# Who makes the one-hots of the first group: VectorE, or ScalarE by a rectified distance

### What does this kernel compute?

```python
deg = jax.ops.segment_sum(jnp.ones_like(col, dtype=x.dtype), col, num_segments=N)
deg_inv_sqrt = jnp.where(deg > 0, jax.lax.rsqrt(jnp.maximum(deg, 1e-12)), 0.0)
norm = deg_inv_sqrt[row] * deg_inv_sqrt[col]

def gcn_layer(h, W, b):
    h = h @ W
    msg = norm[:, None] * h[row]
    agg = jax.ops.segment_sum(msg, col, num_segments=N)
    return agg + b
h = jax.nn.relu(gcn_layer(x, W1, b1))
h = jax.nn.relu(gcn_layer(h, W2, b2))
return gcn_layer(h, W3, b3)
```

### What does the change do?

ScalarE makes the `hot_low` of group 0 of every window (two tiles of six), in a buffer of its own with a half for every other window; VectorE makes all `hot_key` and the `hot_low` of groups 1 and 2. ScalarE computes |key - column| for each tile and then 1 minus that, rectified, for both tiles at once; this is 1 where column and key agree and 0 elsewhere. It does so for the next window, before it waits for the finished bank of the present one. `near_low` is F32 in place of BF16, `win_row_g` lies in the ring's memory, and two key arrays are cut to the columns that are used.

```diff
-        near_low = [sb(f"near_low{v}", [P, DEPTH], BF16, conv) for v in range(2)]
+        near_low = [sb(f"near_low{v}", [P, DEPTH], F32, conv) for v in range(2)]
+        act_low = sb("act_low", [P, 2, GROUP, P], BF16, conv)
...
-            for s in (s_tail_free, s_near, *s_full_free, *s_agg_free, *s_lin, *s_lin_free,
+            for s in (s_tail_free, s_low, *s_full_free, *s_agg_free, *s_lin, *s_lin_free,
                       s_g3_free, s_accd):
...
                             pe.wait_ge(s_hot, w * (2 * BASE // GROUP) + at + 1)
+                            if a == 0:
+                                pe.wait_ge(s_low, w * 2 + c + v + 2)
+                                pe.sem_inc(s_settled_pe, 1)
                             for k in range(GROUP):
-                                mm = count(at % 2 * GROUP + k, a == 0 and k == 0)
+                                slot = at % 2 * GROUP + k
+                                mm = count(act_low[:, v, k, :] if a == 0 else hot_low[:, slot, :], slot,
+                                           a == 0 and k == 0)
                             mm.then_inc(s_hot_free, 1)
...
+            def low_hots(w, v, c):
+
+                act.wait_ge(s_near, w * 2 + c + v + 1)
+                act.wait_ge(s_hot_free, w * (2 * BASE // GROUP) + v * (BASE // GROUP) + 1)
+                act.sem_inc(s_settled_act, 1)
+                here = act_low[:, v % 2, :, :]
+                for k in range(GROUP):
+                    act.activation(act_low[:, v % 2, k, :], iota_low[:], ACT.Abs, bias=near_low[v % 2][:, k:k + 1], scale=-1.0)
+                act.drain()
+                act.activation(here, here, ACT.Relu, bias=one_col[:], scale=-1.0).then_inc(s_low, 1)
+
+            def first_lows(c):
+
+                low_hots(act.snap(wins, min_val=0, max_val=MANY), 0, c)
+
+            def keep_counts(lo, hi, c):
 
                 with act.Fori(lo, hi) as i:
                     w = act.snap(wins, min_val=0, max_val=MANY)
                     for v in range(2):
+                        low_hots(w, v + 1, c)
                         act.wait_ge(s_full[v], w + 1)
+                        act.sem_inc(s_settled_act, 1)
...
+            def key_hot(slot, v, k):
+
+                return dve.tensor_scalar(hot_key[:, slot, :].rearrange("p (a d) -> p a d", a=NG), iota_key[:],
+                                         near_key[v][:, k], None, ALU.is_equal)
+
+            def low_hot(slot, v, k):
+
                 return dve.tensor_scalar(hot_low[:, slot, :], iota_low[:], near_low[v][:, k], None, ALU.is_equal)
 
-            def one_hot_plane():
-                near(0, 0)
-                dve.drain()
+            def one_hot_plane(c):
+                w = dve.snap(windows, min_val=0, max_val=MANY)
+                dve.wait_ge(s_low, w * 2 + c + 1)
+                dve.sem_inc(s_settled_dve, 1)
+                near(0, 0).then_inc(s_near, 1)
                 with dve.Fori(0, NWIN // 2) as i:
                     w = dve.snap(windows, min_val=0, max_val=MANY)
                     for v in range(2):
 
-                        dve.wait_ge(s_near, w * 2 + v + 1)
+                        dve.wait_ge(s_near, w * 2 + c + v + 1)
+                        dve.sem_inc(s_settled_dve, 1)
                         for a in range(BASE // GROUP):
                             at = v * (BASE // GROUP) + a
 
                             dve.wait_ge(s_hot_free, w * (2 * BASE // GROUP) + at + 1)
                             for k in range(GROUP):
-                                hot_row = one_hot(at % 2 * GROUP + k, v, slice(a * GROUP + k, a * GROUP + k + 1))
+                                tile = slice(a * GROUP + k, a * GROUP + k + 1)
+                                hot_row = key_hot(at % 2 * GROUP + k, v, tile)
+                                if a:
+                                    hot_row = low_hot(at % 2 * GROUP + k, v, tile)
                             hot_row.then_inc(s_hot, 1)
                             if a == 1:
 
                                 dve.wait_ge(s_hot, w * (2 * BASE // GROUP) + at)
+                                dve.wait_ge(s_low, w * 2 + c + v + 1)
+                                dve.sem_inc(s_settled_dve, 1)
                                 near(i * 2 + v + 1, 1 - v).then_inc(s_near, 1)
                         n = dve.value_load(win_count[0:1, bass.ds(i * 2 + v, 1)], min_val=1, max_val=DEPTH)
```

More of the change, by code:

```diff
@@ L130, in gnn_kernel @@
         counts = sb("counts", [P, NG * DPAD + DTAIL], F16, conv)
-        edge_key = sb("edge_key", [P, EG * P], F32, conv)
-        edge_low = sb("edge_low", [P, EG * P], BF16, conv)
+        edge_key = sb("edge_key", [P, NB + DEPTH], F32, conv)
+        edge_low = sb("edge_low", [P, NB + DEPTH], BF16, conv)
         iota_key = sb("iota_key", [P, NG, WIN], F16, conv)
@@ L136, in gnn_kernel @@
         win_row_f = sb("win_row_f", [1, 2, NWIN], F32, conv)
-        win_row_g = sb("win_row_g", [1, 2, NWIN], F32, conv)
         win_start = sb("win_start", [1, NWIN + 1], I32, conv)
@@ L154, in gnn_kernel @@
         near_key = [sb(f"near_key{v}", [P, DEPTH], F32, conv) for v in range(2)]
-        near_low = [sb(f"near_low{v}", [P, DEPTH], BF16, conv) for v in range(2)]
+        near_low = [sb(f"near_low{v}", [P, DEPTH], F32, conv) for v in range(2)]
+        act_low = sb("act_low", [P, 2, GROUP, P], BF16, conv)
         hot_f = hot[:].bitcast(F32)
+        win_row_g = hot_f[0:1, 0:2 * NWIN].rearrange("p (k n) -> p k n", n=NWIN)
         aT = [hot_f[:, v * CT * P:(v + 1) * CT * P] for v in range(2)]
@@ L273, in gnn_kernel @@
         s_hot = sem("s_hot")
+        s_low = sem("s_low")
         s_hot_free = sem("s_hot_free")
@@ L634, in _, with count_plane @@
                 pe.reg_mov(r, 0)
-            def count_plane():
+            def count_plane(c):
                 with pe.Fori(0, NWIN // 2) as i:
@@ L640, in count_plane, with count @@
                     for v in range(2):
-                        def count(k, first):
-                            return pe.matmul(bank[v][:, 0:NG * WIN], hot_low[:, k, :], hot_key[:, k, :],
+                        def count(low, k, first):
+                            return pe.matmul(bank[v][:, 0:NG * WIN], low, hot_key[:, k, :],
                                              start=first, stop=False, skip_group_check=True)
@@ L657, in count_plane @@
                                 pe.wait_ge(s_tail, pe.snap(tile_no, min_val=0, max_val=MANY) + 1)
-                                count(2 * GROUP, False).then_inc(s_tail_free, 1)
+                                count(hot_low[:, 2 * GROUP, :], 2 * GROUP, False).then_inc(s_tail_free, 1)
                                 pe.reg_add(tile_no, tile_no, 1)
@@ L732, in _ @@
                     if layer == 0:
-                        count_plane()
+                        count_plane(c)
                     else:
                         with pe.If(np_ > 1):
-                            count_plane()
+                            count_plane(c)
                     pe.wait_ge(s_parts, c + 1)
@@ L813, in _ @@
                 act.wait_ge(s_turned, k + 1)
-                act.copy(to[:], flat[:, 0:EG * P]).then_inc(s_keys, 1)
+                act.copy(to[:], flat[:, 0:NB + DEPTH]).then_inc(s_keys, 1)
             def count_below():
@@ L830, in _ @@
                 act.reg_mov(r, 0)
-            def keep_counts(lo, hi):
+            def low_hots(w, v, c):
[10 more added lines that the diff above has]
+            def keep_counts(lo, hi, c):
                 with act.Fori(lo, hi) as i:
@@ L884, in _ @@
                     if layer == 0:
-                        keep_counts(0, early_windows)
+                        first_lows(c)
+                        keep_counts(0, early_windows, c)
                         with act.If(c < 1):
@@ L894, in _ @@
                                 act.drain()
-                            keep_counts(t * 2 + early_windows, t * 2 + early_windows + 2)
+                            keep_counts(t * 2 + early_windows, t * 2 + early_windows + 2, c)
                         act.drain().then_inc(s_rank, 1)
-                        keep_counts(early_windows + 2 * NT, NWIN // 2)
+                        keep_counts(early_windows + 2 * NT, NWIN // 2, c)
                     else:
                         with act.If(np_ > 1):
-                            keep_counts(0, NWIN // 2)
+                            first_lows(c)
+                            keep_counts(0, NWIN // 2, c)
                     act.drain().then_inc(s_counted, 1)
@@ L1096, in near @@
                 return dve.tensor_copy(near_low[v][:], edge_low[:, bass.ds(t0, DEPTH)])
-            def one_hot(slot, v, k):
-                dve.tensor_scalar(hot_key[:, slot, :].rearrange("p (a d) -> p a d", a=NG), iota_key[:],
-                                  near_key[v][:, k], None, ALU.is_equal)
+            def key_hot(slot, v, k):
```

(13 more changed lines are left out.)

### What does the profiler show before the change?

How to read it: one execution, slowest core, us unless ns; L and a number is a source line. 1 busy time by engine, 2 the same in 40 slices (tenths; PEclk the granted TensorE clock), 3 DMA queues, 4 the chain that set the end, 5 groups by cost and what they waited for, 6 DMA issues and landing times.

```text
span 3006.8 us, 39805 instructions
## 1 busy us (share of the span) xinstructions
PE 2184.5 (73%) x5634; PEld 833.5 (28%) x5635; DVE 2367.2 (79%) x4619; ACT 731.1 (24%) x1140; POOL 1279.8 (43%) x1553
## 2 busy tenths in 40 slices
PE   1775777777895677777877777777777777777772
PEld 0111111113233233333333333333333333333331
DVE  6885888885111799898998988888999888888883
ACT  0123333311000222222222222222222222222221
POOL 2000000032555755555555555555554555555453
PEclk9755555557887688787878787878888887878876
DMA  1000000000000100000000000000000000000010
GB/s 34 7 0 23 0 0 0 0 1 10 17 11 15 13 9 8 9 8 9 8 9 8 9 8 9 8 9 8 9 8 8 9 8 9 8 9 8 8 8 9
DMA packets 87255, 26.27 MB, mean 9 GB/s; under 512 B 63118, under 2 KB 84224, under 8 KB 87104
## 3 DMA queue, kind: packets, MB, share of 16 engines
q0 software_dynamic: 37824, 18.62, 5.2%
q1 hardware_dynamic: 49327, 6.96, 1.5%
q10 hardware_dynamic: 80, 0.43, 0.1%
HBM read 23.30 MB, written 2.51 MB: 9 GB/s over the span
## 4 chain that ended last, share of the span: by engine, by line
PE 31%; DVE 23%; issue 20%; DVEq 15%; POOL 4%; POOLq 4%; DMA 1%; ACT 1%; SPq 0%; ACTq 0%; PEldq 0%; PEld 0%
PE psum_acc L776 23%; DVEq L1393 6%; PE bank L642 4%; DVE eo L1348 4%; PE pw L765 3%; DVE eo L1384 3%; DVE hot L1102 2%; DVE hot L1100 2%; DVE top L1361 2%; DVE eo L1375 2%; DVEq L1363 2%; DVE rden L1400 1%; DVE acc L1391 1%; DVEq L1123 1%; POOLq L551 1%
## 5 line engine op out<-in xcount | busy, mean ns | idle before, releaser
L776 PE MATMUL psum_acc<-eo,ident 128*128 x1856 | 1085.2, 751 | 325.1 <-DVE eo L1384 325.1
L601 POOL DMA_INDIRECT nbr<-table,rec x960 | 927.4, 966 | 292.6 <-issue 292.3
L776 PEld LDWEIGHTS psum_acc<-eo,ident 128*128 128x128 f32 x1856 | 443.6, 246 | 922.9 <-issue 922.8
L1348 DVE TENSOR_TENSOR eo<-pw,nbr 128x1024 f32 (+1 forms) x472 | 555.1, 1217 | 72.4 <-PE pw L765 62.8
L642 PE MATMUL bank<-hot 128*128 128x500 bf16 x974 | 458.8, 604 | 177.5 <-DVE hot L1102 147.6
L1100 DVE TENSOR_SCALAR hot<-iota_key,near_key 128x500 bf16<-128x500 f16 x974 | 339.9, 349 | 118.8 <-PE bank L642 67.7
L596 POOL DMA_INDIRECT attr<-in_edge_attr_dram,rec x120 | 144.5, 1205 | 617.3 <-DMA rec<-unit_recs 606.5
L765 PE MATMUL pw<-wk,termsT 100*128 100x512 bf16 x948 | 289.5, 397 | 125.0 <-DVE eo L1348 75.6
L1384 DVE TENSOR_TENSOR eo<-eo x232 | 273.9, 1222 | 65.2 <-issue 65.2
L1375 DVE TENSOR_TENSOR eo<-eo,bank (+1 forms) x117 | 266.4, 2277 | 0.0
L946 ACT ACTIVATE eo<-eo (+1 forms) x117 | 223.5, 1910 | 171.0 <-DVE eo L1375 171.0
(11 more groups left out here) (211 smaller groups left out, 1588.9 us busy)
## 6 DMA issues: line engine op xcount, KB each, us to landing
nbr<-table,rec POOLq DMA_INDIRECT x960, 2.4
rec<-unit_recs SPq DMA_DIRECT2D x122, 8.0 KB, 1.7
attr<-in_edge_attr_dram,rec POOLq DMA_INDIRECT x120, 2.8
unit_recs<-place SPq DMA_DIRECT2D x27, 64.0 KB, 1.6
shared<-key_row SPq DMA_DIRECT2D x1, 1600.0 KB, 6.6
counts<-in_dst_dram SPq DMA_DIRECT2D x1, 448.0 KB
counts<-in_src_dram SPq DMA_DIRECT2D x1, 448.0 KB
place<-in_src_dram,at_i POOLq DMA_INDIRECT x26, 2.6
```

The lines of the kernel that those rows point to most:

```text
L601: pool.indirect_dma_start(nbr[:, b, j * FEAT:(j + 1) * FEAT], None, table, bass.IndirectOffsetOnAxis(ap=rec[:, b, j:j + 1], axis=0)).then_ ...
L776: mm = pe.matmul(psum_acc[:], ident[:], one(eo[:, bass.ds(ring, 1), j * 2 * CH:(j + 1) * 2 * CH]), start=(j == 0), stop=(j == SLOT - 1))
L1348: dve.tensor_tensor(eo[:, bass.ds(ring, 1), k * 4 * CH:(k + 1) * 4 * CH] .rearrange("p r (c f) -> p (r c) f", f=2 * FEAT), pw[:, 2 * (k % ...
```

### What were the times without the change?

| | before |
|---|---|
| time, median of 3 runs | 3008.02 us |
| profiled execution: its time | 3008.56 us |
| profiled execution: its span | 3006.8 us |
| first and last start of a window's copy (L838) | 77.0 and 694.0 us |
| matmuls of the counting (L642) | 974, mean 604 ns, 458.8 us busy |
| `hot_key` on VectorE (L1100) | 974, mean 349 ns, 339.9 us busy |
| `hot_low` on VectorE (L1102) | 974, mean 251 ns, 244.3 us busy |
| copies of the windows on ScalarE (L838) | 158, mean 575 ns, 90.8 us busy |
| rank activations on ScalarE (L892) | 25, 2.96 us each |
| granted TensorE clock, 250 to 350 us | 0.50 |

### What was predicted before the run?

The prediction took a ring between TensorE and VectorE to bound the counting, on the path. Removed one-hots buy almost nothing; 30 + 4 + 13 = +47 us on 3008 us gave 3055 us, range 3022 to 3080.

### Did it help?

Slower: a run takes 2.6% more time than it did.

The changed kernel takes 3086.28 us (median of 8 runs, 3083.08 to 3088.81), the kernel before 3008.9 us (8 runs beside them). The ratio is 1.0257, with a 95% interval of 1.0246 to 1.0268: 77.4 us slower. The forecast was 3055 us with a range up to 3080 us: right in direction, too small by 31 us.

The account below looks back on a forecast made before the run.

Parts of the forecast that it names:

- the ring: In the counting, TensorE and VectorE waiting on each other in turn; claimed to bound it, at 3.93 us per window.
- VectorE's part of group 0: In the counting, claimed to be in no leg; removing two `hot_low` per window, 51 us in all, buys almost nothing.
- A rank activation holds the next window's one-hots back: ScalarE in the counting: low one-hots ready at about 607.5 where TensorE would start at 606.4; 1.2 us, 25 times, 30 us.
- The stop around the short activations and the first rank: In the counting, where TensorE waits 22.3 us: it gets one window less far before stopping, +4 us.
- A wait more per window: On TensorE in the counting; with the chain through ScalarE, claimed 0.05 to 0.15 us per window, 8 to 24, say 13.
- a chain through ScalarE that fits barely: From group 1's end through ScalarE to group 0, barely fitting 1.6 us; shares the 13 us with the added wait.
- the forecast's 47 us: Sum of the slowdowns claimed in the counting: 30 for rank activations, 4 for the stop, 13 for wait and chain.

### Why was the prediction right in direction and too small?

The changed kernel is 77.4 us slower (3008.9 to 3086.28 us) because three things were added to the path and nothing was taken off it: instructions on TensorE's queue ahead of each window's first matmul (37 us), ScalarE's other work in the way of the one-hots (24 us for the rank activations, 4 for the stop around the short ones), and a shift of the attention loop in VectorE's program (about 10 us of the medians' difference, 13.8 in the profiled executions).

- *VectorE's part of group 0 is in no leg of the ring, so taking two one-hots of six off it buys nothing.* Right. With VectorE making them again as well, unused, the counting took 681.9 us against 681.7; only VectorE's idle time changed, by 53 us. And in the kernel before a wait and an increment more on TensorE made each window 0.09 us longer, so that TensorE's queue, and not VectorE, was what a window waited for.
- *A rank activation holds the next window's one-hots back by 1.2 us, 30 us for 25.* Right in mechanism and about 6 us too large. A window behind one takes 4.77 us where others of its kind take 3.65; but the first of the 25 falls into the stop, and in three windows a seventh tile fills most of the wait (0.43 us are left), so it is 24 us. With each activation cut in two the kernel took 26.8 us less, 24.8 of them in these windows.
- *The stop around the short activations and the first rank costs 4 us more.* Right in size: the two windows there take 4.7 us more, of which 0.5 is the ordinary growth. Its reason, that TensorE gets one window less far before it stops, was not tried alone; the one long interval does come one window earlier in the changed kernel.
- *A wait more per window and a chain through ScalarE that fits barely: 0.05 to 0.15 us per window, say 13 us.* This step failed: it was mis-sized, and its second reason was wrong. A window grew by 0.23 us, 37 us in all. All of it is TensorE's own queue. With ScalarE started 1.1 to 1.4 us earlier, so that its one-hots lay ready up to 1.87 us ahead, the gap ahead of a window's first matmul stayed as it was, 0.64 us (1.18 behind the loop's branch). Without the semaphore increment behind the new wait a window took 0.10 us less and the counting 12.8 us less; a wait and an increment put into the kernel before cost 12.4 us by themselves. The other 0.13 us go with the register arithmetic for the wait's value, 105 ns in one window and 32 ns in the other: without the increment it is the only row that the queue has more than before, and it stands where the weight load would. That it is the cause of the rest was read from the trace and not tried alone. The error was to price a wait as a wait: it came with an increment and a computed value, on a queue whose length was the path.
- *Nothing outside the counting changes.* This was assumed without a word, and it was wrong by about 13 us of the 77.4 (16.6 in the profiled executions, 2.8 ahead of the first division and 13.8 in the attention loop). The loop, untouched, took 1833.1 us against 1819.3. Three increments that run once, put ahead of that loop in the kernel before, made it 1830.9 us and the kernel 13.7 us slower; in both VectorE idles 21.4 us instead of 10.0 ahead of the final sum of each step. The 2.8 us were not looked into; with the three increments they are 3.6.

Against the forecast's 47 us, the queue is 24 us more, the rank activations 6 less, and what lies outside the counting 13 more; together they are the 31 us by which it was too small, within a microsecond.

The Trainium skill, "Perfetto Trace Analysis", section "Sequencer-only Instruction (DRAIN, etc)", says that a profile shows of such an instruction only its execution, and neither its decoding nor the passing on of its semaphore. The traces here agree: in the changed kernel the increment is a row of 51 ns,

```profile
L655 PEldq EVENT_SEMAPHORE  x158: 51/51/51, 73.7 to 755.4; - x158
```

while with it left out a window took 0.10 us less, and the gap in the pair of windows shown was 0.15 us shorter.

### What carries over to other kernels?

Before work is moved off an engine, follow the ring leg by leg and ask whether that work is in a leg at all: an engine that is busy 80% of a stretch, as VectorE was in the counting, can have nothing on the path. Count what the move adds to the queue of the engine that is on the path, instruction by instruction, the increment and the arithmetic of a wait's value among them; a value that needs no arithmetic is the cheaper one, by the 0.10 to 0.16 us that stood beside the arithmetic here. And when a later loop that was not touched changes its time, look at the idle time ahead of its instructions and try a few empty instructions ahead of it before looking for contention.

### What did the runs show of the hardware that was not expected?

- The place of a loop in VectorE's program was worth 11 to 14 us of 3008 here. With the attention loop 3 instructions further on, VectorE idles 21.4 us in 108 steps ahead of each step's final sum (L1394) instead of 10.0; 15 further on (the kernel in which VectorE makes all low one-hots too) it is 10.2 us again and the loop takes 1820.5 us. Which places are good was not worked out. The Trainium skill, "Runtime: NRT & Kernel Launch", section "Instruction fetch mechanics", says that instructions are fetched in sequence ahead of time and that a taken branch can break this; no run here shows whether that is what the 0.1 us are.
- Both kernels do nearly all of the counting with TensorE at the lower level of its clock (granted 0.50, 1.2 GHz), and where the upper one (1.00, 2.4 GHz) is granted the ring does go faster. In the changed kernel it is granted from 542 to 548.5 us; a pair of matmuls takes 0.58 to 0.60 us there and 0.99 to 1.04 us behind it, and the ordinary window that starts at 547.95 takes 3.77 us where others of its kind take 4.17. The window before it, from 543.19 us, takes 4.76 us all the same, since ScalarE was in a rank activation. TensorE's timeline, then the two stretches (us, busy us and instructions by engine, granted clock, DMA share, GB/s):

```profile
544.80 0.60 PE L644 MATMUL bank<-hot 128*128 128x500 bf16 x2 [0.61 <-DVE hot L1131]
547.95 0.58 PE L644 MATMUL bank<-hot,act_low 128*128 128x500 bf16 x2 [2.55 <-ACT act_low L848]
...
551.72 0.99 PE L644 MATMUL bank<-hot,act_low 128*128 128x500 bf16 x2 [1.14 <-DVE hot L1131]
```

```profile
542.00:548.50 6.50, 2.20 (x10) 0.76 (x10) 4.09 (x19) 5.29 (x7) 0.00 (x0) 1.00 0.00 0
550.00:556.50 6.50, 4.57 (x11) 0.96 (x10) 4.68 (x21) 2.86 (x6) 0.00 (x0) 0.50 0.00 0
```

  A printed clock of 1.00 has to be checked against the matmuls. In the kernel in which VectorE makes all low one-hots too, the stretch from 400 to 450 us is printed with 1.00, but its pairs take 0.99 to 1.04 us, the lower level's pace; that trace has no entry of the clock before 487.9 us.
